# A graph network's search for the largest scores: ScalarE makes the low-digit one-hots of every third group

## What was changed

In every third group (g % 3 == 2, 52 of 157) VectorE no longer compares the low digits; ScalarE writes the same one-hots in two passes, |p - x| and then relu(1 - that), the second in place. Between the passes it waits for the first. A semaphore counts its passes; TensorE waits for both passes ahead of such a group, and a load into a slot that ScalarE has read waits for both passes too. Both rings keep their lengths, four slots of digits and three of one-hots. One semaphore of the stores is shared where there were two, which makes room for the new one.

```diff
@@
     RINGX, RINGL = 4, 3
+
+    act_groups = [g for g in range(NX) if g % 3 == 2]
+    act_before = [len([x for x in act_groups if x < g]) for g in range(NX + 1)]
@@
-            sync.dma_start(low_rows.rearrange("a (p l) -> p (a l)", p=P), low_sb).then_inc(low_stored, 16)
+            sync.dma_start(low_rows.rearrange("a (p l) -> p (a l)", p=P), low_sb).then_inc(lists_stored, 16)
@@
                 if layer == 0:
                     sync.wait_ge(turned_back, NQ)
                     sync.wait_ge(bank_filled, NU)
-                    sync.wait_ge(low_stored, 16)
+                    sync.wait_ge(lists_stored, 48)
 
                 def load_low(g):
                     c0, c1 = xgroups[g]
                     if layer or g >= RINGX:
                         sync.wait_ge(low_made, layer * NX + max(g - RINGX + 1, 0))
+                        sync.wait_ge(low_compared, 2 * (layer * len(act_groups) + act_before[max(g - RINGX + 1, 0)]))
@@
+            low_value = totals([g % RINGX for g in range(NX)] * 2, [16] * (2 * NX))
             for layer in range(2):
@@
                 scalar.wait_ge(scores_split, layer + 1)
+                for g in act_groups:
+                    c0, c1 = xgroups[g]
+                    n, slot = (c1 - c0) * P, g % RINGL
+                    done = 2 * (layer * len(act_groups) + act_before[g])
+                    if layer or g >= RINGL:
+                        scalar.wait_ge(picked, layer * NX + max(g - RINGL + 1, 0))
+                    scalar.wait_ge(low_landed[g % RINGX], low_value[layer * NX + g])
+                    scalar.activation(low_hot[:, slot, 0:n], low_ring[:, g % RINGX, 0:n], ACT.Abs, bias=iota_col[:, 0:1],
+                                      scale=-1.0).then_inc(low_compared, 1)
+                    scalar.wait_ge(low_compared, done + 1)
+                    scalar.activation(low_hot[:, slot, 0:n], low_hot[:, slot, 0:n], ACT.Relu, bias=ones[:, 0:1],
+                                      scale=-1.0).then_inc(low_compared, 1)
                 for k in range(ROUNDS_X):
                     copy_round(0, k)
@@
                     slot = g % RINGL
                     if layer or g >= RINGL:
                         vector.wait_ge(picked, layer * NX + max(g - RINGL + 1, 0))
-                    vector.wait_ge(low_landed[g % RINGX], low_value[at])
-                    vector.tensor_scalar(low_hot[:, slot, 0:n * P], low_ring[:, g % RINGX, 0:n * P], iota_col[:, 0:1], None, ALU.is_equal)
+                    if g not in act_groups:
+                        vector.wait_ge(low_landed[g % RINGX], low_value[at])
+                        vector.tensor_scalar(low_hot[:, slot, 0:n * P], low_ring[:, g % RINGX, 0:n * P], iota_col[:, 0:1], None, ALU.is_equal)
                     vector.tensor_tensor(high_off[:, slot, :, :], column_of[:, :, 0:XG],
                                          high_of[:, g * XG:(g + 1) * XG].unsqueeze(1).to_broadcast([P, NB, XG]), ALU.not_equal).then_inc(low_made, 1)
@@
                     tensor.wait_ge(low_made, at + 1)
+                    if g in act_groups:
+                        tensor.wait_ge(low_compared, 2 * (layer * len(act_groups) + act_before[g + 1]))
```

More of the change, by code:

```diff
@@ L327, in edge_network @@
         windows_landed = [sem(f"windows{i}") for i in range(NS)]
-        tabs_stored, compact_zeroed, p_scattered, ranks_stored = (
-            sem(n) for n in ("tabs_stored", "compact_zeroed", "p_scattered", "ranks_stored"))
+        tabs_stored, compact_zeroed, p_scattered, lists_stored = (
+            sem(n) for n in ("tabs_stored", "compact_zeroed", "p_scattered", "lists_stored"))
         o_stored = [sem(f"o_slot{i}") for i in range(RINGO)]
         counts_stored = [sem(f"count_tile{i}") for i in range(2)]
-        low_stored, sides_zeroed, sides_stored, tops_stored, out_stored = (
-            sem(n) for n in ("low_stored", "sides_zeroed", "sides_stored", "tops_stored", "out_stored"))
+        low_compared, sides_zeroed, sides_stored, tops_stored, out_stored = (
+            sem(n) for n in ("low_compared", "sides_zeroed", "sides_stored", "tops_stored", "out_stored"))
         runs_stored = [sem(f"run_rows{i}") for i in range(2)]
@@ L398, in sync_program @@
             sync.wait_ge(pair_made, 3)
-            sync.dma_start(rank_rows.rearrange("s (p l) -> p s l", p=P), pair[:, :, :]).then_inc(ranks_stored, 16)
-            sync.dma_start(first_ranks.rearrange("a (p c) -> p (a c)", p=P), first_rank_i[:, :]).then_inc(ranks_stored, 16)
-            sync.wait_ge(ranks_stored, 32)
+            sync.dma_start(rank_rows.rearrange("s (p l) -> p s l", p=P), pair[:, :, :]).then_inc(lists_stored, 16)
+            sync.dma_start(first_ranks.rearrange("a (p c) -> p (a c)", p=P), first_rank_i[:, :]).then_inc(lists_stored, 16)
+            sync.wait_ge(lists_stored, 32)
             sync.dma_start(first_row[:, 0:P * CB], first_ranks).then_inc(firsts_loaded, 16)
@@ L691, in read_bank @@
                         counts_stored[tau % 2], 16)
-            scalar.wait_ge(ranks_stored, 32)
+            scalar.wait_ge(lists_stored, 32)
             scalar.wait_ge(rows_counted, B)
@@ L989, in vector_program @@
             vector.wait_ge(src_loaded, 16)
-            vector.wait_ge(ranks_stored, 32)
+            vector.wait_ge(lists_stored, 32)
             vector.tensor_scalar(src_ints, src_ints, P - 1, None, ALU.bitwise_and).then_inc(dve.up(), 1)
```

## The program it belongs to

```python
def _gat_conv(x, W, att_src, att_dst, bias, src, dst, n_nodes):
    h = x @ W
    a_src = h @ att_src
    a_dst = h @ att_dst
    e = a_src[src] + a_dst[dst]
    e = jnp.where(e > 0, e, NEG_SLOPE * e)
    m = jax.ops.segment_max(e, dst, num_segments=n_nodes)
    ex = jnp.exp(e - m[dst])
    denom = jax.ops.segment_sum(ex, dst, num_segments=n_nodes)
    alpha = ex / denom[dst]
    msg = alpha[:, None] * h[src]
    out = jax.ops.segment_sum(msg, dst, num_segments=n_nodes)
    return out + bias
...
h = _gat_conv(x, W1, att_src1, att_dst1, b1, src, dst, n_nodes)
h = jax.nn.relu(h)
h = _gat_conv(h, W2, att_src2, att_dst2, b2, src, dst, n_nodes)
```

## Baseline

| | |
|---|---|
| time, median of 3 | 5163.99 us (5162.97 to 5164.09) |
| the profiled execution | 5170.04 us, span 5168.8 us |
| mean granted TensorE clock | 0.917 |
| PE busy | 4112.0 us (80%) |
| DVE busy | 4056.2 us (78%) |
| ACT busy | 2809.0 us (54%) |
| first search, 2462.5 to 2687.5 us: DVE / PE / ACT busy | 218.89 / 189.64 / 0.00 us |
| second search, 3817 to 4042 us: DVE / PE / ACT busy | 223.96 / 193.02 / 0.00 us |
| the same stretches: granted clock, share of DMA engines, GB/s | 1.00 and 1.00, 0.64 and 0.67, 218 and 224 |

### One profiled run, no edit

How to read it: one execution, slowest core, us unless ns; L and a number is a source line. 1 busy time by engine, 2 the same in 40 slices (tenths; PEclk the granted TensorE clock), 3 DMA queues, 4 the chain that set the end, 5 groups by cost and what they waited for, 6 DMA issues and landing times. The chain is left out here.

```text
span 5168.8 us, 98958 instructions
## 1 busy us (share of the span) xinstructions
PE 4112.0 (80%) x35970; PEld 3684.6 (71%) x35970; DVE 4056.2 (78%) x6336; ACT 2809.0 (54%) x3925; POOL 2122.5 (41%) x2116
## 2 busy tenths in 40 slices
PE   4588888888888888884864888898778388889882
PEld 3477777777777777773754888888666278888882
DVE  4477777777777777764974999999769399999996
ACT  2244444444444444443004999999620089999994
POOL 7777777777777777775012000000120300000004
PEclk7799999999999999996986999999889699999996
DMA  5577777777777777772651121121136212212112
GB/s 169 162 214 216 213 209 212 210 217 211 207 216 211 210 213 210 217 216 85 227 191 23 53 63 57 61 62 52 50 124 230 84 45 61 62 55 63 55 58 55
DMA packets 764458, 717.37 MB, mean 139 GB/s; under 512 B 97091, under 2 KB 632699, under 8 KB 764148
## 3 DMA queue, kind: packets, MB, share of 16 engines
q1 hardware_dynamic: 424818, 319.77, 20.5%
q10 hardware_dynamic: 271394, 258.61, 17.6%
q0 software_dynamic: 67936, 135.03, 8.9%
HBM read 536.76 MB, written 176.36 MB: 138 GB/s over the span
## 5 line engine op out<-in xcount | busy, mean ns | idle before, releaser
L543 POOL DMA_INDIRECT ring_a<-Q_table,srcT_i x1563 | 1648.2, 1055 | 476.9 <-issue 475.2
L1540 PE MATMUL ps<-tab_flat,ring_b 128*128 128x129 f32 x12152 | 1493.7, 281 | 65.4 <-DVE ring_b L1215 62.9
L1540 PEld LDWEIGHTS ps<-tab_flat,ring_b 128*128 128x128 f32 x12152 | 1430.3, 196 | 107.5 <-DVE ring_b L1215 105.0
L1204 DVE TENSOR_TENSOR work<-work 128x1024 f32<-128x1024 f32 (+1 forms) x784 | 931.3, 1188 | 44.3 <-ACT work L765 41.1
L762 ACT ACTIVATE work<-work,scores 128x1024 f32<-128x1024 f32 (+1 forms) x784 | 879.5, 1122 | 133.0 <-DVE ring_b L1215 110.1
L1215 DVE SCALAR_TENSOR_TENSOR ring_b<-work,ring_a 128x1024 f32<-128x1024 f32 (+1 forms) x784 | 929.2, 1185 | 4.1 <-PE ps L1540 4.1
L1416 PEld LDWEIGHTS ps<-work,tab_flat 128*128 128x128 bf16 x7936 | 796.1, 142 | 177.3 <-issue 171.8
L1012 DVE TENSOR_TENSOR_SCAN work<-ring_b,work,ps 128x512 f32<-128x512 bf16 x391 | 498.4, 1275 | 513.3 <-PE ps L1389 512.4
L1416 PE MATMUL ps<-work,tab_flat 128*128 128x49 bf16 x7936 | 875.5, 273 | 0.0
L765 ACT ACTIVATE work<-work,slope_src 128x1024 f32<-128x1024 f32 (+1 forms) x784 | 868.0, 1107 | 0.0
L596 POOL DMA_DIRECT2D run_rows<-ring_b x124 | 67.1, 541 | 1879.2 <-ACT ring_b L778 1879.2
(11 more groups left out here) (247 smaller groups left out, 4621.7 us busy)
## 6 DMA issues: line engine op xcount, KB each, us to landing
work<-P_compact SPq DMA_DIRECT2D x1563, 64.0 KB
work<-low_rows SPq DMA_DIRECT2D x312, 320.0 KB, 3.6
ring_b<-rank_rows ACTq DMA_DIRECT2D x194, 512.0 KB, 5.2
run_max<-tab_flat ACTq DMA_DIRECT2D x194, 512.0 KB
ring_a<-counts SPq DMA_DIRECT2D x98, 896.0 KB, 4.9
counts<-ring_a ACTq DMA_DIRECT2D x62, 784.0 KB
ring_a<-Q_table,srcT_i POOLq DMA_INDIRECT x1563
ring_a<-counts SPq DMA_DIRECT2D x14, 672.0 KB, 4.3
```

Source lines behind the costliest of these rows:

```text
L543: pool.indirect_dma_start(out=q_ring[:, g % RING, j - j0, :], out_offset=None, in_=Q_table, in_offset=bass.IndirectOffsetOnAxis(ap=srcT_i[ ...
L1204: vector.tensor_tensor(e_ring[:, u % 3, 0:n], e_ring[:, u % 3, 0:n], f_ring[:, u % 2, 0:n], ALU.max).then_inc(weighed, 1)
L1540: m = tensor.matmul(sums_of(tau), lhsT=a_ring[:, u % RINGA, (tau - a) * P:(tau - a + 1) * P], rhs=tab[:, h, 0:F + 1], start=(h == 0 and (t ...
```

## Measured

Change in run time: +0.79%.

| | before | with the change |
|---|---|---|
| time, median | 5164.04 us (5161.69 to 5169.13, 8 runs) | 5203.12 us (5199.43 to 5214.21, 8 runs) |
| ratio, 95% interval | | 1.0079 (1.0068 to 1.009) |
| first search, first to last maximum | 2456.8 to 2680.7: 223.9 us | 2453.6 to 2699.1: 245.5 us |
| second search | 3818.6 to 4041.5: 222.9 us | 3834.2 to 4078.7: 244.5 us |
| groups in the 150 us from 2500 us, so three groups | 105, 4.29 us | 95, 4.74 us |

The account below looks back on a forecast made before the run. Late low-digit loads for ScalarE were taken to bound the searches: issue, landing, passes and matmuls over two turns, taken as 4.5 us per three groups against 4.30, times 104, +21 us on 5164.04, so 5185 us, range 5154 to 5212.

Parts of the forecast that it names:

- VectorE alone set the pace before: In both searches VectorE's two comparisons and maximum, with hardly a gap, were said to take 4.30 us for three groups.
- TensorE had slack: In both searches TensorE was put at about 1.0 us of matmuls per group plus 0.15 us until its result counts.
- the change could save 0.46 us in three groups: One VectorE comparison in three removed from 4.30 us, over 104 turns at most 48 us, if nothing else became the limit.
- ScalarE's two passes are a chain of 2.8 us: In every third group, two dependent ScalarE passes over 1,280 elements, estimated at 1.4 us each.
- must fit two turns, 9.35 us: Low-digit loads for ScalarE: 1.5 us to issue, 3.8 landing, 4.05 passes and matmuls, giving 4.7 us a turn, +42 us.
- Loads issued further apart should land nearer the short end: Low-digit loads in the searches: shorter landings, so 4.5 us for three groups was taken, +21 us.
- the term for TensorE: Matmuls of a ScalarE group until their result counts, put at 1.15 us within the 4.05 us.
- The lower bound of that sum: The two-turn load sum with the shortest landing, 3.1 us, was given as 4.4 us for three groups, +10 us.
- the slot's chain of 4.1 to 4.2 us: If loads arrive early, ScalarE's single one-hot slot limits: -10 to -20 us, about 5149 us; chance of faster 0.18.
- the prediction's sum less one pass: The two-turn sum of issue, landing, passes and matmuls without one 1.4 us ScalarE pass: 4.03 us for three groups.

## Looking back

### Why the prediction of a slower kernel was right, and its size too small

The main cause: the loads of the low digits came too late for ScalarE. Of ScalarE's 104 first passes 61 started on a landing load and 41 when TensorE had freed the slot of one-hots. Three groups took 4.74 us against 4.29 before, and the searches 490.0 us against 446.8. With six slots of digits in place of four, so that each load goes out two groups earlier, and nothing else, the kernel with the change went from 1.0079 (1.0068 to 1.009) to 0.998 (0.9971 to 0.999) of the kernel before, while the same six slots in the kernel before gave 1.0001. With six slots of one-hots it stayed at 1.0095 (1.0078 to 1.0112).

Point by point:

- **VectorE alone set the pace before, TensorE had slack, and the change could save 0.46 us in three groups, at most 48 us.** This step was wrong. In the kernel before, VectorE took 1.45 us from one maximum to the end of the marks of the group two further on, TensorE started 0.15 us later, needed 1.23 us, and the maximum came 0.04 us after that: 2.87 us for two groups, 4.30 for three. The prediction had about 1.15 us for TensorE and took its waiting for VectorE as slack; from marks to maximum it is 1.42 us. So VectorE's own time for three groups was not 4.30 but about 4.09 us: a group with a comparison took it 1.36 us where it no longer waited. With six slots of digits and of one-hots and VectorE two groups ahead, three groups took 3.62 us, which is 4.09 - 0.46, and the kernel 0.9881 of the time before (0.9865 to 0.9898), some 61 us less.
- **ScalarE's two passes are a chain of 2.8 us.** Right. Measured were 2 x 1.362 us and 0.03 us between them, 2.75 us. By the Trainium skill, "ScalarE: Activation LUTs", Rules for kernel authors, an instruction costs about 0.3 us and 0.83 ns an element; worked out for 1,280 elements that is an estimate of 1.36 us, and the trace agrees.
- **A load goes out when VectorE has finished the group four earlier, and the issue, the landing, the passes and the matmuls must fit two turns, 9.35 us.** This was the right mechanism. One load was issued at 2602.2 us, landed 3.7 us later, and ScalarE started at 2606.01. Two turns took 9.48 us there and 9.47 in the mean of both searches. That the sum came so close is partly luck, as two terms were off by about 0.2 us in opposite ways: the landing was 3.6 us and not 3.8, and from the landing to the maximum it took 4.28 us (0.08, 2.76 and 1.44) and not 4.05.
- **Loads issued further apart should land nearer the short end, so 4.5 us for three groups and +21 us instead of 4.7 us and +42 us.** Here the size was lost. Landings did become shorter: those of ScalarE's own loads went from 3.8 to 3.5 us in the median (3.6 in the mean), where 4.5 us needed 3.45. Over two turns that leaves 0.2 us, and the term for TensorE another 0.2 us, together the difference between 4.5 and 4.7 us. The searches lost 43.2 us, and the time came to 5203 us where 5185 was forecast. The lower bound of that sum was also miscalculated: with the shortest landing (1.5 + 3.1 + 4.05) / 2 is 4.33 us and +3 us, not 4.4 and +10. By the Trainium skill, "DMA: Bandwidth & Descriptors", Anatomy of one DMA, a transfer costs about 2.0 us and its bytes at 436 GB/s, on the path of GpSimd; for 327,680 bytes that is an estimate of 2.8 us. These loads are SyncE's, and from 2500 to 2650 us the shortest took 3.1 us, the median 3.6; the measurement decides.
- **If the loads came early enough, the slot's chain of 4.1 to 4.2 us would remain, and about 5149 us.** With six slots of digits the gain was 0.2%, about 10 us, and three groups took 4.21 us. The slot's chain was about as long as said: passes, starts and matmuls came to 4.20 us. But it was not the only limit. Freeing the slots of one-hots as well left the time at 0.9983 (0.9973 to 0.9993) and three groups at 4.21 us, because VectorE, one group ahead, waited 0.37 us for TensorE once in three groups, just where the comparison had been taken away. Two groups ahead the wait was gone. That the comparison had been hiding TensorE's time was missing from the prediction.

Two things are left open. With ScalarE's second pass left out and four slots of digits, three groups took 4.33 us, where the prediction's sum less one pass gives 4.0. The trace has the difference in the time from the pass to the maximum, 1.83 us where 1.15 to 1.25 had been put, and in a landing of 4.0 us; why the first of these grew was not isolated. And more lookahead was run only together with both longer rings and the change, so its share in the 61 us is an estimate (22 us, from 4.30 - 4.09 us over 104 turns).

### What to carry to other kernels

A consumer that takes longer from landing to result needs its loads issued earlier by as much; a ring that was long enough for the fast engine need not be for the slow one, and a trace in which loads hardly ever end a wait (once in 150 us, 0.3 us, before the change) says nothing about that. Write the loop as a cycle (who frees the slot, issue, landing, passes, matmuls, over how many turns), take the median landing of the loads concerned, and read the time from the last input to the next engine's start from a timeline instead of counting matmuls alone.

An engine that is busy 98% of a stretch need not set the pace alone. If its instructions start a constant few hundredths of a microsecond after another engine's end, the two hand work to and fro, and relieving one of them gives back less than its relief: with loads and slots in plenty, 0.46 us less work for VectorE made a turn only 0.09 us shorter, 4.21 against 4.30 us. Here one group of lookahead gave back most of the saving of the relief; longer rings and more lookahead together turned it into time.

### What the runs showed of the hardware

- In the kernel before TensorE started 0.15 us after VectorE's marks were done in 310 of 314 groups, and VectorE's maximum started 0.04 us after TensorE's last matmul in 311. The profile listed almost no idle time of VectorE for it, 2.6 us in 150: from the start of the marks to the next maximum it was 0.32 to 0.47 us there, and 0.32 us with two groups of lookahead, when the result had long been there.
- A pass of ScalarE over 1,280 bf16 elements took 1.362 us with a bias per partition, and 1.270 us in the run with one pass, which had none.
- After the change 45 loads went out less than 0.8 us behind another; they landed after 4.65 us in the median, against 3.6 us for all.
- The loads, replicated to 128 partitions, reached 272 GB/s at 0.82 of the DMA engines, against 230 GB/s before.
